# Softmax scores in two 64-row halves of the matrix array, transposed scores three head pairs behind the natural ones, and a bias product of full height

## The chip, the cores and the metric

The kernel runs on one core of one Trainium2 chip. The metric is the device time of one execution in microseconds (us), the median of several runs. The engines are TensorE (PE in the profile; its weight loads are PEld), VectorE (DVE), ScalarE (ACT), GpSimd (POOL) and SyncE (SP), which here only issues DMAs.

## The reference

Two transformer layers over x of shape 16 x 512 x 256 in fp32. Each layer modulates with scales, shifts and gates that come from a conditioning vector. Only the parts that the change touches are written out; the names are those of the reference, shortened.

```python
mod = (silu(L0_c) @ L0_wmod).reshape(16, 6, 1, -1)       # sa, ca, ga, sb, cb, gb
h = layernorm(x) * (1 + ca) + sa
q, k, v = h @ Wq.T, h @ Wk.T, h @ Wv.T                    # 16 heads of 16
scores = where(causal, q @ k.T * 16 ** -0.5, -inf)        # per batch and head: 512 x 512
x = x + ga * ((softmax(scores) @ v) @ Wo.T)
...                                                       # layer 0's ffn, layer 1's linear attention
lilora = up_aux @ (lora_up @ (lora_down @ down_aux))
h = layernorm(x) * (1 + cb) + sb
x = x + gb * (h @ W.T + b + h @ lilora.T)                 # the last stage of the kernel
```

## The kernel before, in words

The program has five phases with a barrier between them: `setup_phase` (top-k of the logits, modulations, gates, an identity matrix), `attention_phase` for the softmax layer (tiles named `soft_`), an ffn phase, `chunked_phase` for the linear attention (`lin_`), and the output phase (`out_`). The change touches the first, the second and the last.

**Softmax phase.** Each engine runs bodies b = -1 to 16, one for each of the 16 batches and two of ramp; the middle ones are a loop. A body has 8 pairs of heads p, each with 5 units u, so 40 slots. In a slot PE does the products of one unit of the natural scores (queries on partitions, tile `nat`, three PSUM banks) and one unit of the transposed scores (keys on partitions, tile `st`, two banks). DVE reads each natural unit and takes row maxima into `mcol` (`maxima`, L587). PE transposes `mcol` ("mt", L729), ACT copies it negated to `mrow` (L525) and issues a small DMA that writes it as one more row of `pack` (L529). The transposed product then yields scores with the row maximum subtracted, and ACT's exponential (`exp_unit`, L495) puts them into `pT`. POOL masks the diagonal blocks of `pT` (L471). `values` (L720) multiplies `pT` with v for four heads at once, each in its own 32 columns of the array. The transposed scores of a pair come two pairs after the natural ones (`pair_of`), the values four pairs after.

**pack.** fp32 products are made of three fp32r ones (high x high, high x low, low x high), which here lie below each other as 3 x 16 = 48 rows (`ROWS`). `pack` has 96 such rows (`MAX_ROW`): a pair's first head uses rows 0 to 47, its second rows 48 to 95, and the other 48 are zero. So each score product has 96 rows, or 97 with the maximum. SP fills `pack` in four groups G of four heads, 12 DMAs of 64 KB each (`fill`, L404), as soon as the transposed products of the batch before have read the group.

**Shared products.** The other PE work of a body shares two PSUM banks `gen` and stands in the table `SHARED` as (what, part, batch offset, slot): "hT" transposes of the normalised rows, "qk", "v" and "o" the projections, "nrm" and "aT" transposes of the attention output, "mt" the maxima. `ACT_STEPS` and `DVE_STEPS` say how many slots later ACT and DVE read the bank. PE waits before each until the bank's last user has been read (`bank_free`). `mt` goes between the scores and the values of a slot, the others behind the values.

**Start of the softmax phase.** SP loads the first batch (`norm.load`) and the projection weights, DVE takes statistics and splits the weights into high and low halves (L567, L569), ACT normalises, POOL fills all of `pack` with zeros and ones (L434, L437).

**Output phase.** A body makes one batch: two parts of two row tiles t. For each t, PE adds the bias by two products of height 1 (`ones`, L1812 and L1813: bias high and bias low), then six 128 x 256 products (L1816). Between the parts it transposes the next batch (L218). ACT modulates the transposed rows twice (L225, L231), DVE makes the low half (L238), multiplies with the gate (L130) and takes the statistics of the batch after next.

## Time and profile before

| | us |
|---|---|
| median of 3 runs | 2211.9 |
| lowest, highest | 2210.58, 2229.98 |
| the profiled execution | 2215.9 |
| its span, first to last instruction | 2214.1 |
| mean granted TensorE clock | 0.924 of 2.4 GHz |

Times are read from the profiled execution. In its timelines neighbouring instructions of one group are merged into one row: start, time from the first start to the last end, and behind the names the count. Matmuls are pipelined, so the pitch of PE's work is read from start to start and not from the durations. L12 is line 12 of the kernel before.

### The profile page before, as it was taken

How to read it: one execution, taken by the hardware profiler on the slowest of the kernel's cores; microseconds unless marked ns; L12 is line 12 of the kernel's file. 1: busy time of each engine (PE TensorE's matmuls, PEld its weight loads, DVE VectorE, ACT ScalarE, POOL GpSimd, SP SyncE). 2: the span in 40 equal slices, each digit the busy share in tenths (PEclk: the TensorE clock that was granted, in tenths of full speed). 3: DMA queues.
4: the chain of work that ended last, by engine and by line, in shares of the span. 5: the costliest groups of instructions: out<-in, count | busy, mean ns of one | idle time of the engine just before them, and what ended most of it. 6: DMA issues, size and time to landing. Idle time of an engine off the chain costs nothing. (4 is left out here: it accounts for less than half of the span.)

```text
span 2214.1 us, 50977 instructions
## 1 busy us (share of the span) xinstructions
PE 1966.4 (89%) x16634; PEld 1586.0 (72%) x16634; DVE 1449.5 (65%) x4213; ACT 1065.8 (48%) x2001; POOL 502.9 (23%) x719
## 2 busy tenths in 40 slices
PE   3699999999999999679799999959988889895998
PEld 2567667766666676458699999948877778784776
DVE  4677778778777887345566666646765657563565
ACT  1366666666666665334333333235544455452453
POOL 2322222222222222200011111122222222121232
PEclk7799999999999999889899999979999999997566
DMA  2444444444444444088111111011111111112232
GB/s 97 78 84 96 92 94 99 89 93 94 93 89 89 98 94 91 33 190 191 77 58 38 47 47 38 29 57 55 50 47 42 55 64 33 64 45 96 87 114 85
DMA packets 81169, 172.17 MB, mean 78 GB/s; under 512 B 19340, under 2 KB 31076, under 8 KB 80740
## 3 DMA queue, kind: packets, MB, share of 16 engines
q1 hardware_dynamic: 78948, 169.41, 30.5%
q8 instruction: 100, 1.64, 0.3%
q10 hardware_dynamic: 2048, 0.53, 0.1%
q14 instruction: 73, 0.60, 0.1%
HBM read 85.39 MB, written 33.62 MB: 54 GB/s over the span
## 5 line engine op out<-in xcount | busy, mean ns | idle before, releaser
L587 DVE CUSTOM_DVE_ANT_0 soft_nat<-soft_nat,soft_neg_mask 128x512 f32<-128x512 f32 (+3 forms) x1024 | 479.1, 515 | 145.6 <-PE soft_nat L688 131.2
L495 ACT ACTIVATE soft_pT<-soft_st 128x512 f32<-128x512 f32 x640 | 375.2, 599 | 319.2 <-PE soft_st L706 317.5
L471 POOL TENSOR_SCALAR_AFFINE_SELECT soft_pT<-soft_pT 128x256 f32<-128x256 f32 (+1 forms) x384 | 176.9, 482 | 618.6 <-ACT soft_pT L495 579.5
L706 PE MATMUL soft_st<-soft_pack 97*128 97x512 f32 (+3 forms) x1024 | 292.0, 347 | 26.8 <-DMA soft_pack<-soft_mrow 25.1
L688 PE MATMUL soft_nat<-soft_pack 96*128 96x512 f32 (+3 forms) x1024 | 281.7, 337 | 12.3 <-DVE soft_mcol L587 10.9
L688 PEld LDWEIGHTS soft_nat<-soft_pack 96*128 96x128 f32 x1024 | 175.2, 192 | 58.3 <-issue 25.8
L706 PEld LDWEIGHTS soft_st<-soft_pack 97*128 97x128 f32 x1024 | 166.7, 192 | 50.8 <-DMA soft_pack<-soft_mrow 44.5
L1600 ACT ACTIVATE ffn_g<-ffn_up 128x512 f32<-128x512 f32 x128 | 76.5, 598 | 221.3 <-PE ffn_up L1643 220.9
L720 PE MATMUL soft_pv<-soft_pT,soft_vaug 128*32 128x512 f32 (+3 forms) x2048 | 166.6, 443 | 1.5 <-ACT soft_oT L515 1.5
L952 POOL TENSOR_SCALAR_AFFINE_SELECT lin_pT<-lin_pT 128x512 f32<-128x512 f32 x128 | 78.6, 635 | 338.7 <-ACT lin_pT L977 338.7
L1065 DVE TENSOR_TENSOR lin_pT<-lin_st,lin_tri 128x512 f32<-128x512 f32 x128 | 82.2, 684 | 95.0 <-PE lin_st L1146 93.5
L587 DVE DVE_READ_ACCUMULATOR2_ANT soft_mcol<- 128x1 f32 x1024 | 144.2, 141 | 0.0
L1656 PE MATMUL ffn_down<-ffn_w_hi,ffn_g_hi 128*128 128x256 f32 x512 | 143.1, 280 | 0.0
L1656 PE MATMUL ffn_down<-ffn_w_lo,ffn_g_hi 128*128 128x256 f32 x512 | 142.9, 279 | 0.0
L1656 PE MATMUL ffn_down<-ffn_w_hi,ffn_g_lo 128*128 128x256 f32 x512 | 142.6, 278 | 0.0
L720 PEld LDWEIGHTS soft_pv<-soft_pT,soft_vaug 128*32 128x32 f32 x2048 | 54.2, 110 | 103.3 <-issue 99.7
L1622 DVE CAST ffn_g_hi<-ffn_g 128x512 fp32r<-128x512 f32 x128 | 58.9, 460 | 88.9 <-ACT ffn_g L1600 88.3
L1624 DVE TENSOR_TENSOR ffn_g_lo<-ffn_g,ffn_g_hi 128x512 fp32r<-128x512 f32 x128 | 103.2, 806 | 4.4
L1146 PE MATMUL lin_st<-lin_qT,lin_km 32*128 32x128 f32 x2048 | 82.9, 295 | 24.6 <-issue 24.6
L194 POOL TENSOR_TENSOR ffn_ln_rstd<-ffn_ln_veps,top_minus_half 128x4 f32<-128x4 f32 x16 | 16.2, 1016 | 374.8 <-DVE ffn_ln_veps L190 374.8
L1656 PEld LDWEIGHTS ffn_down<-ffn_w_hi,ffn_g_hi 128*128 128x128 f32 x512 | 96.3, 188 | 5.6
L1656 PEld LDWEIGHTS ffn_down<-ffn_w_lo,ffn_g_hi 128*128 128x128 f32 x512 | 96.1, 188 | 5.9
(234 smaller groups left out, 4489.4 us busy)
## 6 DMA issues: line engine op xcount, KB each, us to landing
soft_pack<-soft_split SPq DMA_DIRECT2D x768, 64.0 KB, 2.4
soft_ln_x<-in_x SPq DMA_DIRECT2D x16, 512.0 KB, 3.6
soft_xres<-in_x SPq DMA_DIRECT2D x16, 512.0 KB, 3.8
x_after<-soft_xres SPq DMA_DIRECT2D x16, 512.0 KB, 2.6
comp_raw<-in_b SPq DMA_DIRECT2D x32, 256.0 KB, 4.7
comp_raw<-in_a SPq DMA_DIRECT2D x32, 256.0 KB, 4.5
ffn_x<-x_after SPq DMA_DIRECT2D x16, 512.0 KB, 3.7
x_after<-ffn_x SPq DMA_DIRECT2D x16, 512.0 KB, 2.9
```

What stands on the lines that cost most here:

```text
L471: e.affine_select(out=part, in_=part, pattern=[[0, part.shape[1]], [1, P]], compare_op=ALU.is_ge, fill=0.0, base=0, channel_multiplier=-1) ...
L495: e.activation(dst, bank[:], ACT.Exp, scale=float(HD) ** -0.5).then_inc(s[f"exp{i}_done"], 1)
L587: mm = e.tensor_tensor_reduce(bank[:, at:at + keys], bank[:, at:at + keys], neg_mask[:, S - keys:S], 1.0, LOWEST, ALU.add, ALU.max, cols[: ...
L688: mm = e.matmul(bank[:, at:at + keys], pack[0:MAX_ROW, 0, hd, P * t:P * t + P], pack[0:MAX_ROW, 1, hd, 0:keys], start=(i == 0), stop=True, ...
L706: mm = e.matmul(bank[:, at:at + S - P * t], pack[0:rows, 1, hd, P * t:P * t + P], pack[0:rows, 0, hd, P * t:S], start=True, stop=True, ski ...
L720: mm = e.matmul(pv[32 * hd:32 * hd + 32, P * j:S], vaug[par][:, j, 4 * G + hd, :], pT[G % 2][:, sl, at:at + S - P * j], start=(j == 0), st ...
L952: e.affine_select(out=rows, in_=rows, pattern=[[0, T], [1, P]], compare_op=ALU.is_ge, fill=0.0, base=0, channel_multiplier=-1).then_inc(s[ ...
L1065: e.tensor_tensor(pT[part % 2][:, i, :].rearrange("p (t x) -> p t x", t=T), st[i][:].rearrange("p (t x) -> p t x", t=T), tri[:].rearrange( ...
L1146: mm = e.matmul(st[a][:, cols], km[rows, ev, c, cols], qT[rows, c, cols], start=True, stop=True, tile_position=(32 * a, 0), skip_group_che ...
L1600: e.activation(g32[:, j % 2, :], up[j % 2][:], ACT.Gelu_apprx_tanh).then_inc(s["gelu_done"], 1)
L1624: e.tensor_tensor(g[1][:, j % RING, :], g32[:, j % 2, :], g[0][:, j % RING, :].bitcast(F32), ALU.subtract).then_inc(s["g_lo_done"], 1)
L1656: mm = e.matmul(bank[:, t % 2 * D:(t % 2 + 1) * D], g[z][:, j % RING, t * P:(t + 1) * P], w2[a][:, j, :], start=(i == 0 and j == 0 and t % ...
```

## The change

1. `pack` gets two halves of 64 rows (`TILE`): a pair with even p lies in rows 0 to 47, one with odd p in rows 64 to 111, with the maximum in row 48 or 112. Each score product now has 48 or 49 rows. The zero rows are gone, and POOL writes only ones rows, with 2 memsets in place of 8.
2. The transposed scores follow three pairs behind the natural ones (`LAG = 3`) and are issued alternately with them, each with the one of the same width; the two then always lie in different halves. The values follow five pairs behind.
3. `SHARED` and the two step tables are new.
4. SP's fills stand in odd p, and in p = 1 behind the store of an earlier batch.
5. The first batch's load, statistics and normalisation and the split of the weights move into the setup phase (classes `Weights`, `Norm`).
6. In the output phase the bias is one product of 128 rows and 512 columns for a part: `pick` has ones in rows 0 and 32 and zeros elsewhere, `bias_rows` the high half in row 0 and the low half in row 32, each twice. The small weights are loaded ahead of the second batch.

The code for the linear layer inside `attention_phase` goes too; the program did not call it.

```diff
-MAX_ROW = 2 * ROWS
+TILE = 64
...
+    LAG = 3
+    SHARED = [("hT", 0, 1, 1), ("hT", 1, 1, 2), ("mt", 7, -1, 4), ("nrm", 1, -1, 6), ("mt", 0, 0, 9), ("qk", 0, 1, 9),
...
-                        bt, G = (b + 1, p // 2 - 2) if p >= 4 else (b, p // 2 + 2)
-                        if valid(bt, n):
-                            fill(bt, G)
+                    bt, q = before(b + 1, p, LAG + 2)
+                    if q % 2 == 0 and valid(bt, n):
+                        fill(bt, q // 2)
...
-            for G in range(4):
-                heads = slice(HEADS4 * G, HEADS4 * G + HEADS4)
-                e.memset(pack[0:MAX_ROW, :, heads, :].bitcast(F32), 0.0).then_inc(s["pads_set"], 1)
...
+            for i in range(2):
+                top = TILE * i + TILE // 2
+                e.memset(pack[top:top + TILE // 2, 1].bitcast(F32), 1.0).then_inc(s["pads_set"], 1)
...
+                for i in range(2):
+                    if i < len(natural):
+                        gi, t, at = natural[i]
+                        keys = P * (t + 1)
+                        top, hd = region(p, gi)
+                        rows = slice(top, top + ROWS)
+                        mm = e.matmul(nat_bank(5 * p + u)[:, at:at + keys], pack[rows, 0, hd, P * t:P * t + P],
+                                      pack[rows, 1, hd, 0:keys], start=(i == 0), stop=True, skip_group_check=True)
...
+                    if i < len(turned):
+                        gi, t, at = turned[i]
+                        top, hd = region(q, gi)
+                        rows = slice(top, top + ROWS + 1)
...
+                        mm = e.matmul(st[(5 * q + u) % len(st)][:, at:at + S - P * t], pack[rows, 1, hd, P * t:P * t + P],
+                                      pack[rows, 0, hd, P * t:S], start=True, stop=True, skip_group_check=True)
...
+            norm.load(e, 0)
+            weights.load(e, lambda i: stage[:, i])
...
+            norm.all_statistics(e, 0)
+            weights.split(e, lambda i: stage[:, i])
...
+                        e.matmul(out[par][part][:], pick[:], bias_rows[:].rearrange("p r d -> p (r d)"), start=True, stop=False,
+                                 skip_group_check=True)
...
-                            e.matmul(dst, ones[:], bias_parts[0][:], start=True, stop=False)
-                            e.matmul(dst, ones[:], bias_parts[1][:], start=False, stop=False)
```

PE in the softmax loop, two neighbouring slots of one pair, before (`nat`, `st`: natural and transposed scores; `soft_gen<-top_ident,soft_mcol`: an "mt"; REGISTER_ALU and ISA rows compute the values that waits compare with):

```order
L688 MATMUL soft_nat2<-soft_pack 128x384
L688 MATMUL soft_nat2<-soft_pack 128x128
L706 MATMUL soft_st1<-soft_pack 128x128
L706 MATMUL soft_st1<-soft_pack 128x384
L50 REGISTER_ALU
L688 MATMUL soft_nat0<-soft_pack 128x512
L50 REGISTER_ALU
L706 MATMUL soft_st0<-soft_pack 128x512
L338 ISA
L729 MATMUL soft_gen1<-top_ident,soft_mcol 72x128
```

And two such slots in the changed kernel, with the shared product between them (`soft_gen<-top_ident,soft_oT`: a "nrm"):

```order
L633 MATMUL soft_nat0<-soft_pack 128x384
L645 MATMUL soft_st1<-soft_pack 128x384
L633 MATMUL soft_nat0<-soft_pack 128x128
L645 MATMUL soft_st1<-soft_pack 128x128
L341 REGISTER_ALU
L671 REGISTER_ALU
L673 MATMUL soft_gen1<-top_ident,soft_oT 128x128 x4
L50 REGISTER_ALU
L633 MATMUL soft_nat1<-soft_pack 128x512
L50 REGISTER_ALU
L645 MATMUL soft_st0<-soft_pack 128x512
```

Natural and transposed products of one width now take turns, one for one, and the transposed unit's two products have changed places.

SP in the first body of the softmax loop, before (L404: a fill of `pack`; L387: the store of an earlier batch):

```order
L168 DMA soft_ln_x<-in_x 128x1024
L50 ISA
L396 ISA
L404 DMA soft_pack<-soft_split 16x2x512 x12
L386 REGISTER_ALU
L387 ISA
L387 DMA x_after0<-soft_xres 128x1024
```

And after (L383 is the store, L399 the fill):

```order
L168 DMA soft_ln_x<-in_x 128x1024
L382 ISA
L383 ISA
L383 DMA x_after0<-soft_xres 128x1024
L50 ISA
L392 ISA
L399 DMA soft_pack<-soft_split 16x2x512 x12
```

The body's first fill has moved behind the store. PE in the output phase, one part, before:

```order
L1812 MATMUL out_out<-out_b_hi,out_ones 128x256
L1813 MATMUL out_out<-out_b_lo,out_ones 128x256
L1816 MATMUL out_out<-out_w_hi,out_ln_h_hi 128x256 x2
L1816 MATMUL out_out<-out_w_lo,out_ln_h_hi 128x256 x2
L1816 MATMUL out_out<-out_w_hi,out_ln_h_lo 128x256 x2
L1812 MATMUL out_out<-out_b_hi,out_ones 128x256
L1813 MATMUL out_out<-out_b_lo,out_ones 128x256
```

After:

```order
L1770 MATMUL out_out<-out_bias_rows,out_pick 128x512
L1776 MATMUL out_out<-out_w_hi,out_ln_h_hi 128x256 x2
L1776 MATMUL out_out<-out_w_lo,out_ln_h_hi 128x256 x2
L1776 MATMUL out_out<-out_w_hi,out_ln_h_lo 128x256 x2
L1776 MATMUL out_out<-out_w_hi,out_ln_h_hi 128x256 x2
```

Four products of height 1 in each part have become one of height 128.

## Rows read from the trace of the kernel before

**Rows 1.** The page's granted TensorE clock in 40 slices of 55.4 us, in tenths.
```profile
PEclk7799999999999999889899999979999999997566
```

**Rows 2.** Busy time by engine (x instructions) in windows: softmax steady, output phase steady.
```profile
220.00:850.00 630.00, 599.55 (x4425) 440.24 (x4423) 493.72 (x1888) 391.15 (x795) 174.03 (x323) 0.99 0.45 93
2056.00:2187.00 131.00, 126.73 (x560) 104.22 (x560) 85.52 (x207) 66.73 (x113) 36.01 (x27) 0.65 0.25 92
```

**Rows 3.** The same window view for L587 on DVE alone, 220 to 850 us.
```profile
220.00:850.00 630.00, 378.28 (x1537) 0.99 0.45 93
```

**Rows 4.** Who waited for whom, 220 to 850 us: total us, times, longest.
```profile
PEld soft_st L706 <- DMA soft_pack<-soft_mrow: 30.4, 44, 1.8
...
DVE soft_split L633 <- ACT soft_split L543: 24.3, 49, 1.0
```

**Rows 5.** Timeline in the softmax loop, PE and one of SP: start, us, line, names, count.
```profile
300.90 0.40 PE L688 MATMUL soft_nat<-soft_pack 96*128 96x384 f32 x2
301.14 0.50 PE L706 MATMUL soft_st<-soft_pack 97*128 97x128 f32 x2
301.48 0.40 PE L688 MATMUL soft_nat<-soft_pack 96*128 96x512 f32 x1
301.71 0.40 PE L706 MATMUL soft_st<-soft_pack 97*128 97x512 f32 x1
301.95 0.28 PE L729 MATMUL soft_gen<-top_ident,soft_mcol 128*72 128x128 f32 x1
302.16 1.28 PE L720 MATMUL soft_pv<-soft_pT,soft_vaug 128*32 128x512 f32 x16
...
303.71 0.50 PE L706 MATMUL soft_st<-soft_pack 97*128 97x128 f32 x2
...
305.71 10.69 SPq L404 DMA_DIRECT2D soft_pack<-soft_split  x16
```

**Rows 6.** Timeline of PE in the linear attention, around products of 32 rows.
```profile
1599.72 0.40 PE L1215 MATMUL lin_gen<-lin_w_hi,lin_ln_h_lo 128*128 128x256 f32 x2
1600.05 1.17 PE L1146 MATMUL lin_st<-lin_qT,lin_km 32*128 32x128 f32 x32
1601.15 0.66 PE L1188 MATMUL lin_gen<-top_ident,lin_oT 128*128 128x128 f32 x4
1601.65 0.49 PE L1208 MATMUL lin_gen<-top_ident,lin_kT 128*128 128x128 f32 x3
```

**Rows 7.** Timeline of the end of the setup and the softmax phase's start.
```profile
20.54 0.48 DVE L1372 TENSOR_SCALAR top_mods<-set_pm 128x32 f32<-128x32 f32 x4 [6.39 <-PE set_pm L1396]
...
37.35 0.36 SPq L168 DMA_DIRECT2D soft_ln_x<-in_x  x1
...
44.35 3.51 POOL L434 MEMSET soft_pack<- 96x4096 f32 x1
...
56.56 3.08 DVE L244 CAST soft_ln_h_hi<-soft_ln_h 128x512 fp32r<-128x512 f32 x1
...
62.46 1.22 PE L746 MATMUL soft_gen<-soft_ln_h_hi,soft_w_hi 128*128 128x512 f32 x2 [12.71 <-DVE soft_ln_h_lo L246]
```

**Rows 8.** Timeline of the output phase: the bias products at the low clock, later at the high one; one round of ACT and DVE.
```profile
2116.56 0.58 PE L1812 MATMUL out_out<-out_b_hi,out_ones 1*128 1x256 f32 x1
...
2118.86 0.58 PE L1812 MATMUL out_out<-out_b_hi,out_ones 1*128 1x256 f32 x1
...
2122.34 0.78 ACT L225 ACTIVATE out_ln_h<-out_hT,top_mods 128x512 f32<-128x512 f32 x1 [6.25 <-PE out_hT L218]
...
2125.23 0.69 DVE L238 TENSOR_TENSOR out_ln_h_lo<-out_ln_h,out_ln_h_hi 128x512 fp32r<-128x512 f32 x1 [0.64 <-ACT out_ln_h_hi L231]
...
2129.50 0.38 PE L1812 MATMUL out_out<-out_b_hi,out_ones 1*128 1x256 f32 x1
...
2130.83 0.38 PE L1812 MATMUL out_out<-out_b_hi,out_ones 1*128 1x256 f32 x1
...
2131.89 1.28 DVE L238 TENSOR_TENSOR out_ln_h_lo<-out_ln_h,out_ln_h_hi 128x512 fp32r<-128x512 f32 x2
```

287 lines of the change are left out of this document (121 added, 166 removed), and 7 rows, old and new, of the table SHARED.

## The prediction

> **What bounds the kernel now.** I read the granted clock first, then the busy time of stretches, then who waited for whom, then PE's timeline. The clock is near full in the softmax phase (slices 3 to 16) and low only where PE is sparse, above all at the end [rows 1]. In the softmax loop PE is busy 599.6 of 630 us, DVE 493.7, ACT 391.2 [rows 2]. A body has 368 PE products (128 for scores, 128 for values, 72 for projections, 40 transposes), so 4425 products are 12.0 bodies of 52.4 us. DVE's busy time is 41.1 us of a body, ACT's 32.6. PE sets the pace: DVE and ACT idle, and what they wait for is PE.
>
> PE's body can be counted by pitch, start to start. A unit of one 512-column product costs 0.23 or 0.24, one of 384 + 128 costs 0.24 natural and 0.34 transposed [rows 5]; two of 256 I take as half of a 512 each, 0.24 together. So a pair's scores are 2 x 0.47 + 2 x 0.58 + 0.48 = 2.58 us, eight pairs 20.6. Projections: 24 x 0.235 + 48 x 0.12 = 11.4. Transposes of 128 columns go at 0.11, 40 of them 4.4. Values: from the mt at 301.95 to 303.71 are 1.76 us; less the mt (0.11) and the natural 384 + 128 (0.24) that is 1.41, eight times 11.3 [rows 5]. Sum 47.7. Of the other 4.7 us, 2.5 are PE's weight loads waiting for the maximum's row (30.4 us in 12 bodies) [rows 4].
>
> **The scores.** What speaks for two halves running together is the linear attention: 32 products of 32 rows, in four row strips, start within 1.10 us [rows 6], so each strip's turn costs 0.11 for four products, where full-height products of that width cost 0.11 each. If two 64-row halves do the same, natural and transposed products of one width cost what one costs: 2 x 0.235 + 2 x (0.18 + 0.11) + 0.24 = 1.29 a pair, 10.3 a body. That saves 10.3. The other bound is no overlap, saving 0; no row shows a 64-row product beside another, and I take the first, because the four strips are its nearest row.
>
> The Trainium skill, "TensorE: Matmul & The Clock Gate", section on packing small matmuls, gives 3.07x for four row tiles of 512 columns; by it an estimate for two is 1.5x and the scores would be about 13.4 in place of 10.3. The strips in this trace come out near 4x.
>
> **The changes of mode.** From the last two products ahead of the 32-row ones (1599.72) to the second group of transposes (1601.65) are 1.93 us. Pure pitches are 2 x 0.12, 8 x 0.11 and 4 x 0.11, so about 0.35 is the price of going to another row height and back [rows 6]. Before, only the values (32 columns) change the mode, and their 1.41 includes it. After, the shared products lie between half-height scores: 14 slots hold them without values, and slot 2 holds values and a transpose. 14 x 0.35 + 0.2 = 5.1 us a body. Lower bound 0 (half height counts as no other mode), upper 0.5 each, 7.2.
>
> The Trainium skill, "TensorEngine Tiling (Array Packing)", Key Properties, says that a change of tiling mode drains TensorE, though one of tile alone does not. The trace's 0.35 agrees; by the same rule the turns between the two halves are free.
>
> PE's floor after: 10.3 + 11.4 + 4.4 + 11.3 + 5.1 = 42.5. The wait for the maximum's row goes, as it now has six slots from mt to use instead of three.
>
> **Who is late next.** DVE does the same work: 41.1 busy, plus the 2.0 a body in which qk_lo waits for ACT's qk_hi (24.3 us in 12) [rows 2, 4]: 43.1. Both floors are nearly equal, but their load lies in different pairs, and only three natural banks lie between them. Maxima are 378.3 / 12 / 8 = 3.9 a pair [rows 3]; the other 9.6 + 2.0 us go to the pairs by `DVE_STEPS`. PE's pairs have 1.29 + 1.41 and their shared work. So for pairs 0 to 7:
> PE 4.5, 5.3, 4.5, 3.9, 4.5, 5.8, 6.7, 6.7
> DVE 5.8, 4.5, 5.7, 6.2, 4.4, 4.6, 6.8, 6.1
> The larger of each pair add up to 46.8. Three banks smooth some of it; waits across engines and short low-clock stretches add some. I take 47.5, between 43.1 and 50.5 (each of the three engines, now 75 to 90% busy, losing its waits in turn). ACT's exponentials have only two banks.
>
> The change also moves SP's first fill of a body behind the store, which waits for POOL's add, which stands behind the masks of slots 5 to 9. Twelve DMAs take 12/16 of 10.7 = 8.0 us to issue [rows 5]. They begin about 3 us after slot 9 and are needed at slot 20, in my sum 13.8 us after slot 9 (1.9 for its mt and qk, then 5.7 and 6.2). That is just in time; at PE's own floor (10.3) it would not be, which bars a body much under 45.
>
> Gain 52.4 - 47.5 = 4.9, over 15.5 bodies (in body 0 three pairs have no transposed partner): 76 us. At the end, after the last natural unit, 15 transposed units remain instead of 10: +3.
>
> **The start.** Load, statistics, normalisation and the split move into the setup phase. DVE has 6.4 us of idle time there before the modulations [rows 7]. The moved DVE work (4 statistics, 8 passes over the weights) is about 6.5 us and may push them by 2 or 3; the gates' chain at the end of the setup has its own waits for PE and absorbs that: cost 0, at worst 6. The phase then begins with the transposes at 37.4 instead of SP's load at 37.35 [rows 7]. POOL's two memsets have 4096 elements a row like the 3.51 us one, and a DVE cast beside a memset takes 3.08 [rows 7]. I let each of the two casts that PE waits for be held to the end of a memset, at 41.1 and 44.9; the low half takes 0.69 as in [rows 8], and the first projection starts at 45.8 instead of 62.46. Gain 16.7, between 10.7 (setup 6 longer) and about 21 (casts not held).
>
> **The output phase.** 560 products at 40 a body are 14 bodies in 131 us: 9.36 each, at a clock of 0.65 [rows 2]. A row tile costs 2.30 at the low clock and 1.33 at the high one [rows 8]; six products are 6 x 0.21 or 6 x 0.12 of it, so the two height-1 products with their changes of mode cost 1.02 or 0.62. After, one 512-column product a part costs 0.43 or 0.24. PE's body goes from 4 x 2.30 + 1.7 = 10.9 to 2 x (0.43 + 12 x 0.21) + 1.7 = 7.6 (low), from 6.2 to 4.2 (high). Next late: the ring part 0 (3.0), first transposes (1.2), ACT and DVE from 2122.34 to 2125.92 (3.6), 7.8 at the low clock; DVE's own round from 2125.92 to 2133.17, 7.3 [rows 8]. I take 7.8: (9.36 - 7.8) x 16 = 25, between 12 (8.6) and 33 (7.3). The reordered weight loads hide behind the statistics: under 0.5.
>
> **Sum.** The profiled execution took 2215.9: - 76 + 3 - 16.7 - 25 = 2101. It lies 4 above the median of 2211.9, so 2097.
>
> **Rivals.**
> A. The banks smooth everything and DVE's floor rules: body 44. For it: DVE seldom idles when PE is ahead; against: the late fill. 2097 - 15.5 x 3.5 = 2043.
> B. The coupling costs more (the fill late, ACT's two banks, overlap of 1.5x only): body 49.5, 2128. For it: three engines at equal floors; against: in most pairs one of PE and DVE has 0.8 us or more to spare.
> C. The halves do not run together, so the change doesn't do what it says: PE 52.8, body 53.5 with the switches unpaid. 2097 + 15.5 x 6 = 2190. Against: the strips.
> D. Slower: the clock. In the output phase, where PE streams sparsely, the granted clock is 0.65 of full [rows 1, 2]. Half-height products with a pause at each change of mode could bring the softmax loop there. At the low level every pitch doubles, and a body takes some 79 us. Decisive from 28% of the loop's time at the low level: body 56.3, 2097 + 15.5 x 8.8 = 2233, 1% over the median. At 35%, body 58.5: 2097 + 15.5 x 11 = 2267. Against: the linear attention, with its 32-row strips, keeps 0.8 to 1.0 [rows 1].
>
> **How the numbers follow.** Forecast 0.57, A 0.13, B 0.22, C 0.05, D 0.03. The range takes A and B and the bounds of the start (6) and the output phase (13) beyond B: 2040 to 2160. A change of 1% is about what a measurement can tell from none. Faster by over 1% are the forecast, A and B, 0.92; within 1% C, 0.05; slower D, 0.03.
>
> **What would show it.** Right: natural and transposed products starting within 0.02 us of each other; a body of 46 to 49 us; PE's share of the loop under 95% and DVE's near 87%; no wait for the maximum's row; the first projection near 46 us; output bodies of 7.3 to 8. Wrong: start-to-start of 0.23 between the two halves (C), a clock under 0.9 in slices 3 to 15 (D), PE waiting for `soft_pack<-soft_split` at slot 20 (B), or a setup phase several us longer.

## The result: slower, against the forecast

The changed kernel took 2253.9 us (median of 4 runs, 2244.8 to 2256.2) against 2211.2 for the kernel before in the same session: ratio 1.021, 95% interval 1.014 to 1.028. The forecast was 2097 and faster, its range ended at 2160. Sign and range were both missed.

Three phases changed, and they went different ways. Phase marks from the traces, before and after:

| | before | after | difference |
|---|---|---|---|
| first score product, us | 79.1 | 64.2 | - 14.9 |
| from it to the last gated rows of the softmax phase | 853.9 | 949.7 | + 95.8 |
| a softmax body (mean of bodies 3 to 14) | 52.3 | 57.3 | + 5.0 |
| from the output phase's first statistics (end of them) to the end | 169.8 | 132.7 | - 37.1 |
| span | 2214.1 | 2253.5 | + 39.4 |

Bodies 3 to 14 make 60.1 of the 95.8 us. The first three bodies make 16.0, and the last body and the end of the phase the other 19.7. All bodies and stops below are counted in the profiled execution of each run.

The granted clock by slices, where [rows 1] had the same view. The softmax phase (slices 3 to 16) has fallen from almost all nines to eights and nines, and the output phase at the end has risen from 5 and 6 to 7 to 9:

```profile
PEclk7788999888899888877989999997999999999798
```

Windows of after: the softmax loop, in place of the first of [rows 2], then the output phase. Columns: window, its length, busy us (x instructions) of PE, PEld, DVE, ACT, POOL, granted clock, DMA share, GB/s.

```profile
220.00:850.00 630.00, 538.83 (x4050) 333.97 (x4048) 457.17 (x1738) 356.17 (x727) 165.12 (x297) 0.91 0.40 86
2130.00:2250.00 120.00, 79.32 (x539) 74.08 (x537) 94.08 (x226) 74.88 (x124) 40.88 (x31) 0.90 0.34 121
```

PE no longer fills the softmax loop: it is busy 538.8 of 630 us, at a clock of 0.91 where it was 0.99. DVE and ACT are idle for longer too. No engine is the bound by its busy time; they wait for one another. The waits of after (engine, line, names, who released it: total us in the window, times, longest), beside [rows 4]:

```profile
DVE soft_nat L554 <- PE soft_nat L633: 126.6, 103, 2.2
...
PEld soft_nat L633 <- DVE soft_mcol L554: 54.1, 94, 1.9
...
PE soft_gen L673 <- ACT soft_oT L495: 46.1, 44, 1.6
...
PE soft_nat L633 <- DVE soft_mcol L554: 18.3, 20, 1.7
...
PE soft_nat L633 <- DMA soft_pack<-soft_split: 9.3, 6, 1.7
```

The wait for the maximum's row is gone, as forecast. A wait that the forecast did not have stands in its place, and is larger: PE at L673, the transposes for `nrm`, waits for ACT's copy of the values' bank (L495), 44 times, 46.1 us in 11 bodies.

PE's timeline of after shows both the step that was right and the one that was not (start, us, engine, line, names, tile; in brackets the idle time ahead and who ended it):

```profile
359.73 0.63 PE L686 MATMUL soft_gen<-soft_ln_h_lo,soft_w_hi 128*128 128x512 f32 x2
360.29 0.50 PE L633 MATMUL soft_nat<-soft_pack 48*128 48x512 f32 x1
360.29 0.50 PE L645 MATMUL soft_st<-soft_pack 49*128 49x512 f32 x1
360.63 0.33 PE L633 MATMUL soft_nat<-soft_pack 48*128 48x384 f32 x1
360.63 0.33 PE L645 MATMUL soft_st<-soft_pack 49*128 49x384 f32 x1
360.80 0.22 PE L633 MATMUL soft_nat<-soft_pack 48*128 48x128 f32 x1
...
360.86 0.44 PE L633 MATMUL soft_nat<-soft_pack 48*128 48x512 f32 x1
361.51 0.50 PE L645 MATMUL soft_st<-soft_pack 49*128 49x512 f32 x1 [0.21 <-ACT soft_pT L480]
...
365.24 0.40 PE L686 MATMUL soft_gen<-soft_ln_h_lo,soft_w_hi 128*128 128x512 f32 x1
365.57 0.49 PE L633 MATMUL soft_nat<-soft_pack 48*128 48x512 f32 x1
...
366.08 0.22 PE L645 MATMUL soft_st<-soft_pack 49*128 49x128 f32 x1
...
366.13 0.60 ACT L480 ACTIVATE soft_pT<-soft_st 128x512 f32<-128x512 f32 x1 [1.19 <-PE soft_st L645]
366.63 0.59 ACT L495 ACTIVATE soft_oT<-soft_pv 128x512 f32<-128x512 f32 x1
...
367.36 0.30 PE L673 MATMUL soft_gen<-top_ident,soft_oT 128*128 128x128 f32 x1 [1.06 <-ACT soft_oT L495]
...
372.25 0.49 PE L633 MATMUL soft_nat<-soft_pack 48*128 48x512 f32 x1 [1.66 <-DMA soft_pack<-soft_split]
```

The reader is to see four things. Natural and transposed products start together (360.29, 360.63): the halves overlap. At 366.08 PE has finished slot 16, and the `nrm` products would be next; ACT comes to the copy only at 366.63, behind the exponential of slot 15, and PE stands still for 1.06 us. At 372.25 it is the fill that is late (slot 20). And at 361.51 the transposed product starts 0.65 us behind its natural partner, as its bank waits for an exponential, but only 0.21 us of that is idle time in the trace, since the natural product was still in flight. Such hidden waits count in no list of PE's own idle time.

The stops and the low clock go together. Bodies 3 to 14 of after have 20 stretches at the low level. Each has a stop of PE in the 6 us ahead of it, in 19 of them one of 1.0 us or more, most often the `nrm` wait, the late fill or the wait for the natural bank at slot 3.

### The profile page after: what moved, and what is told of

Same layout as the page of the kernel before. It is cut to its first block and busy times, and to the rows that moved or that the text cites. A ratio compares the mean times of both kernels' runs of the same rounds, so it can differ in the third digit from the quotient of the medians.

```text
span 2253.5 us, 50778 instructions
## 1 busy us (share of the span) xinstructions
PE 1906.8 (85%) x16538; PEld 1452.0 (64%) x16538; DVE 1446.3 (64%) x4213; ACT 1065.5 (47%) x2001; POOL 495.9 (22%) x717
## 5 line engine op out<-in xcount | busy, mean ns | idle before, releaser
L480 ACT ACTIVATE soft_pT<-soft_st 128x512 f32<-128x512 f32 x640 | 365.9, 598 | 389.0 <-PE soft_st L645 381.1
L458 POOL TENSOR_SCALAR_AFFINE_SELECT soft_pT<-soft_pT 128x256 f32<-128x256 f32 (+1 forms) x384 | 183.5, 506 | 704.5 <-ACT soft_pT L480 704.5
L633 PE MATMUL soft_nat<-soft_pack 48*128 48x512 f32 (+3 forms) x1024 | 292.4, 386 | 39.6 <-DVE soft_mcol L554 23.1
L645 PE MATMUL soft_st<-soft_pack 49*128 49x512 f32 (+3 forms) x1024 | 296.8, 388 | 8.8 <-ACT soft_pT L480 8.6
L633 PEld LDWEIGHTS soft_nat<-soft_pack 48*128 48x128 f32 x1024 | 178.6, 205 | 146.0 <-DVE soft_mcol L554 71.2
L660 PE MATMUL soft_pv<-soft_pT,soft_vaug 128*32 128x512 f32 (+3 forms) x2048 | 200.2, 518 | 0.0
L645 PEld LDWEIGHTS soft_st<-soft_pack 49*128 49x128 f32 x1024 | 178.3, 206 | 27.4 <-ACT soft_pT L480 22.3
L660 PEld LDWEIGHTS soft_pv<-soft_pT,soft_vaug 128*32 128x32 f32 x2048 | 59.5, 122 | 121.4 <-issue 121.3
L673 PE MATMUL soft_gen<-top_ident,soft_oT 128*128 128x128 f32 x256 | 48.1, 319 | 72.0 <-ACT soft_oT L495 72.0
```

Of the source, the lines that this page charges most:

```text
L458: e.affine_select(out=part, in_=part, pattern=[[0, part.shape[1]], [1, P]], compare_op=ALU.is_ge, fill=0.0, base=0, channel_multiplier=-1) ...
L480: e.activation(dst, bank[:], ACT.Exp, scale=float(HD) ** -0.5).then_inc(s[f"exp{i}_done"], 1)
L633: mm = e.matmul(nat_bank(5 * p + u)[:, at:at + keys], pack[rows, 0, hd, P * t:P * t + P], pack[rows, 1, hd, 0:keys], start=(i == 0), stop= ...
L645: mm = e.matmul(st[(5 * q + u) % len(st)][:, at:at + S - P * t], pack[rows, 1, hd, P * t:P * t + P], pack[rows, 0, hd, P * t:S], start=Tru ...
L660: mm = e.matmul(pv[32 * hd:32 * hd + 32, P * j:S], vaug[par][:, j, 4 * G + hd, :], pT[G % 2][:, sl, at:at + S - P * j], start=(j == 0), st ...
```

## The experiments

Four numbers are used for each run: the ratio of its median to that of the kernel before; the body (mean of bodies 3 to 14); the stops (idle time ahead of PE's products, in a body); and the low time (us of a body in which the trace grants 0.5, 1.2 GHz, not 1.0, 2.4 GHz). At the low level PE takes twice as long, so about half the low time is lost (in after PE is busy for 9.7 of the 10.5 us). Runs were taken in several sessions, in which the median of the kernel before lay between 2203 and 2213 us. So runs of different sessions are compared by their ratios or by their phases.

| run | median us | ratio (95%) | body | stops | low time |
|---|---|---|---|---|---|
| before | 2211 | | 52.3 | 2.5 | 1.1 |
| after | 2254 | 1.021 (1.014 to 1.028) | 57.3 | 8.2 | 10.5 |
| e1_copy | 2221 | 1.006 (1.004 to 1.009) | 55.4 | 5.8 | 11.1 |
| e2_fill | 2238 | 1.014 (1.009 to 1.019) | 55.4 | 7.1 | 7.4 |
| e3_both | 2192 | 0.992 (0.989 to 0.995) | 53.4 | 4.6 | 8.2 |
| e4_onehalf | 2493 | 1.128 (1.122 to 1.134) | 72.9 | 3.7 | 37.3 |
| e6_start_out | 2172 | 0.986 (0.981 to 0.991) | 52.2 | 2.5 | 0.9 |
| e7_tune | 2188 | 0.991 (0.988 to 0.994) | 53.8 | 4.7 | 9.7 |
| e8_filler | 2182 (1 run) | | 54.8 | 4.0 | 8.2 |
| e9_full | 2200 | 0.998 (0.995 to 1.001) | 54.1 | 2.5 | 4.3 |
| e10_spread | 2164 | 0.983 (0.979 to 0.987) | 52.5 | 3.4 | 3.4 |
| e11_short | 2174 (1 run) | | 52.6 | 4.2 | 7.7 |
| e12_onehalf | 2450 (1 run) | | 69.9 | 1.5 | 35.3 |
| e13_lag2 | 2194 | 0.996 (0.993 to 0.999) | 54.2 | 4.1 | 8.2 |
| e14_grouped_mt | 2175 | 0.984 (0.981 to 0.988) | 52.5 | 3.8 | 3.1 |
| e15_tall | 2165 | 0.980 (0.977 to 0.984) | 52.5 | 3.9 | 2.8 |
| e16_spread_tall | 2158 | 0.977 (0.973 to 0.980) | 52.0 | 3.5 | 2.0 |
| e17_shortexp | 2117 (1 run) | | 49.6 | 2.8 | 2.3 |
| e18_shortboth | 2062 (1 run) | | 46.0 | 1.0 | 0.0 |

### The two misplaced waits

e1_copy moves ACT's copy two slots earlier:

```diff
-                        if u == 0:
-                            bg, first = before(b, p, LAG + 4)
+                        if u == 3:
+                            bg, first = before(b, p, LAG + 3)
```

> Edit on the changed kernel: ScalarE's copy of pv into oT, which the nrm products read, is made at unit 3 of the pair before instead of unit 0 of the odd pair, two slots earlier. Theory 1 (a missed wait): the table puts nrm one slot behind that copy, so TensorE stands still about 1.1 us four times a body (4.4 of a body's 57.3 us). With the copy earlier that wait goes, and with it some of the low-clock stretch behind it: body 51.5 to 53.5, whole time 2254 - 15.5 x 4 to 6 = 2160 to 2190. Rival (the clock): the granted clock falls because half-height products stream sparsely, whatever waits there are; then the wait's time comes back elsewhere, the granted clock stays near 0.90 and the whole time stays above 2230. Rival (the bound): another engine sets the body, and the nrm gap moves to another wait of TensorE: above 2230 with a clock that is unchanged and other gaps grown by 4 us a body.

The `nrm` wait is gone from the list, but the run gained only 33 us, half of the least that was expected (64). It lies between the ranges of the theory and of the rivals. Two reasons show. The low time did not fall (11.1). And a shorter loop made the late fill worse: its stop at slot 20 grew from 1.4 to 2.1 us a body (in the list from 9.3 us to 21.6).

```profile
PE soft_nat L633 <- DMA soft_pack<-soft_split: 21.6, 11, 2.5
```

e2_fill issues SP's fill ahead of the store, and e3_both makes both edits:

```diff
+                    bt, q = before(b + 1, p, LAG + 2)
+                    if q % 2 == 0 and valid(bt, n):
+                        fill(bt, q // 2)
                     if p == 1 and valid(b - 2, n):
                         store(b - 2)
...
-                    bt, q = before(b + 1, p, LAG + 2)
-                    if q % 2 == 0 and valid(bt, n):
-                        fill(bt, q // 2)
```

> Edit on the changed kernel: SyncE issues its fill of pack ahead of the store and the gate's load instead of behind them. Theory (the late fill of the prediction): TensorE waits 1.4 us at slot 19/20 of a body for the DMA of the fill, so 1 to 1.4 us a body go, and the low-clock stretch behind that gap shortens too: 2254 - 15.5 x 1 to 2.5 = 2215 to 2238. Rival: the packed heads are late because the qk_lo split that the fill reads is late (qk 1 stands at slot 14 now, 10 before), not because SyncE stands behind the store: then nothing changes, 2245 to 2260.

> Both edits of e1_copy and e2_fill together on the changed kernel. If the two waits are independent: the sum of the two gains, about 2254 - 80 - 25 = 2150 (2125 to 2175), body near 51, granted clock of the softmax loop back to 0.95 or more. If they hide one another, or one bound stands behind both: no better than the better one of the two alone. If the clock itself is the cause: above 2220.

e2_fill gained 16 us, as its theory said, at the lower end. Together the two edits gave 62, more than 33 + 16. The fill's stop that e1_copy had made worse is gone too (under 0.1 us at slot 20 in e3_both), whereas e2_fill had left the `nrm` waits as they were, 1.07 us each. They turn a loss of 2% into a gain of 1%. But e3_both missed its own range (2125 to 2175) and its body of 51: its low time is 8.2 us a body.

### Is the overlap real, and what does the height do to the clock?

e4_onehalf (on the changed kernel) and e12_onehalf (on e3_both) put all heads into the same rows; e9_full (on e3_both) gives every head 96 rows, half of them zero, as before:

```diff
-    pack = m.sb("pack", [P, 2, HEADS // 2, S], F32R)
+    pack = m.sb("pack", [P, 2, HEADS, S], F32R)
...
-        return TILE * (p % 2), 2 * (p // 2) + gi
+        return 0, 2 * p + gi
```

e9_full has both of these changes and takes its products over twice the rows:

```diff
-                        rows = slice(top, top + ROWS)
+                        rows = slice(top, top + 2 * ROWS)
...
-                        rows = slice(top, top + ROWS + 1)
+                        rows = slice(top, top + 2 * ROWS + 1)
```

> Edit on the changed kernel: all eight pairs of heads lie in rows 0 to 48 of the array, none in rows 64 to 112; order, waits, table and number of products are those of the changed kernel. It takes the overlap of the two halves away and nothing else. Theory (the halves do overlap, worth 10.3 us a body of TensorE's time, of which some lies in what are waits now): natural and transposed products start 0.23 us apart instead of 0.00, body 57.3 + 6 to 10 = 63 to 67, whole time 2254 + 15.5 x 6 to 10 = 2345 to 2410. With denser streaming the granted clock of the loop rises towards 0.97, which would hold it to about 60 (2300). Rival (the overlap is worth nothing, for the body is set by waits on other engines): below 2280.

> Edit on e3_both: all heads in rows 0 to 48, as in e4_onehalf. Beside e9_full (the same order and waits, full-height products, low clock in 4.3 us of a body) it shows whether the height of the products alone moves the granted clock: TensorE streams as densely in both. Theory (it does): low clock in over 20 us of a body, body 66 to 72, whole time 2390 to 2480. Rival (the low clock of e4_onehalf, 31 us of a body, came from its stops at the nrm products, which are gone here): low clock under 10 us of a body, body 60 to 62, whole time 2300 to 2330.

> Edit on e3_both: every head lies in rows 0 to 47 with rows 48 to 95 zero and the maximum's row at 96, as in the kernel before, so the scores are full-height products without overlap and without changes of mode at the shared products; table, lag and waits are those of e3_both. TensorE's floor: 20.6 in place of 10.3 for the scores, and 5.1 less for changes of mode: + 5.2. Theory (the halves are worth having, by what they save less the changes of mode and less what the lower clock costs): with the granted clock back at 0.98, stretches of 4.1 us a body are won back, and stops of up to 4 are filled by the longer scores, so body 51 to 54 and whole time 2165 to 2210: about even with e3_both. Rival (the halves' saving is real time whatever else): body 57 to 58.6, 2250 to 2275.

Without the overlap a plain slot takes 0.57 us where 0.34 did, and e4_onehalf is 239 us slower than after, above the expectation: of the 15.5 us more in its body, 13.4 are the clock (half of 26.8 us more low time). The pair e12_onehalf and e9_full shows the clock's part best, as both have the order, table and lag of e3_both. Two windows each, first of e12_onehalf, then of e9_full (columns as above):

```profile
220.00:850.00 630.00, 616.08 (x3309) 419.39 (x3309) 380.92 (x1419) 295.39 (x594) 135.62 (x243) 0.75 0.32 70
330.00:360.00 30.00, 30.00 (x115) 18.59 (x116) 16.00 (x62) 10.15 (x21) 5.08 (x10) 0.50 0.38 88
```

```profile
220.00:850.00 630.00, 600.13 (x4280) 434.64 (x4283) 482.33 (x1829) 378.71 (x771) 175.70 (x314) 0.96 0.41 90
330.00:360.00 30.00, 28.34 (x195) 20.71 (x195) 23.40 (x88) 17.55 (x37) 9.85 (x17) 0.94 0.43 99
```

From 330 to 360 us PE of e12_onehalf is busy for 30.00 of 30 us and is granted 0.50 all the while. With 96-row products it is busy for 28.34, and granted 0.94. So it isn't standing still that keeps the clock low there. The same work in products of 48 and 49 rows has 35.3 us of low time a body, with 96 and 97 rows 4.3. A stop seems to start a low stretch in both runs, but a shorter one is enough in e12_onehalf (the longest stop near the start of a stretch was 0.2 to 1.3 us, in e9_full 0.8 to 1.4), and the clock then stays low for longer: up to 47.8 us, against 6.8 in e9_full. Two things differ between these runs: the height of the score products, and the changes of mode between them and the full-height products, which e9_full has only at the values. Which of the two keeps the clock low isn't shown. The Trainium skill, "TensorE: Matmul & The Clock Gate", section on the HAM clock gate, says that the gate goes by how busy TensorE has been. By that rule e12_onehalf, busy all through that window in the trace, would be at the high level; it is at the low one, and the measurement decides.

With the halves side by side (e3_both) the low time is 8.2, twice that of e9_full. The totals differ by 8 us in the halves' favour (13 by the ratios), but that isn't the worth of the halves: the first score product of e9_full comes 12.9 us later (77.4 against 64.5), as its memsets of `pack` take 20.8 us. From there to the last gated rows e9_full takes 877.2 us and e3_both 881.0. Bodies 3 to 14 are 0.7 us shorter each with the halves, 8 us in all, and the last body and the end of the phase 11 us longer, with 44.4 us at the low level against 3.4. So on this table the halves gave the softmax phase nothing. On paper it was 10.3 less 5.1, 5.2 us a body.

e8_filler asked whether the clock falls because PE stands still. It repeats a transposed product twice ahead of the natural wait, in six slots:

```diff
+                    for _ in range(2):
+                        e.matmul(st[(5 * q + u) % len(st)][:, at:at + S - P * t], pack[rows, 1, hd, P * t:P * t + P],
+                                 pack[rows, 0, hd, P * t:S], start=True, stop=True, skip_group_check=True)
```

> Edit on e3_both: at slots 3, 4, 5, 6, 21 and 22, ahead of the wait for the natural bank, TensorE does the first transposed product of the unit twice more (it is overwritten by the same product behind it, so nothing is left out). Twelve products of 384 or 512 columns, some 2.6 us a body at the high clock, of which a part lies in the stops of slots 3, 6, 21 and 22. Theory (the granted clock falls where TensorE has stood still): the low-clock stretches, 8.2 us of a body, shrink to under 4, which gives 2 us back; body 52.5 to 54, whole time 2175 to 2205. Rival (the clock falls with half-height products whatever the stops are): the stretches stay at 8 us or more and the body grows by 1.5 to 2.6 us: 2215 to 2235.

Its low time is 8.2, unchanged, and its body 1.4 us longer, close to what the rival said. The whole time (2182) is the theory's. It came out below e3_both only because the linear attention phase of this one run was 20 us shorter (560.6 against 581.1), which the edit doesn't touch; with the 20 us it would be 2202, still the theory's range. One run's total is a poor witness for one phase. And the test is not clean: the stops of slots 3, 6 and 22 went, but at slot 0 of five of the twelve bodies stood a new stop of 2.6 to 3.6 us that e3_both doesn't have, and the sum of stops fell only from 4.6 to 4.0. So it doesn't show what the clock does where PE stands still for less.

### The side parts alone

e6_start_out is the kernel before with the new setup and output phases.

> Edit on the kernel before: it keeps its softmax loop, its table and its heads of 96 rows, and takes only the changed kernel's setup phase (weights, statistics and normalisation of the first body moved there) and its output phase (bias of both halves in one product). Theory (the two side parts of the change are independent gains of about 15 and 37 us, and the softmax loop alone makes the changed kernel slower): 2212 - 52 = 2160, between 2150 and 2172. Rival (the side parts' gains are partly an effect of the phases around them, or the earlier start is lost in the first bodies): 2172 to 2195.

By its ratio it gains 1 to 2%, some 32 us, at the edge of theory and rival. In the profile the output phase takes 134.6 us (169.8 before) and the first score product comes at 70.4 (79.1; 64.2 in after), as GpSimd's eight memsets of `pack`, 22 us, stay. Its softmax phase takes 851.5 us (853.9 before). So the side parts gain, and the softmax loop alone made the changed kernel slower.

### Where the shared products stand

e7_tune mends the remaining stops of e3_both one by one:

```diff
-              ("nrm", 3, -1, 26), ("v", 1, 1, 26), ("mt", 4, 0, 29), ("aT", 0, -1, 29), ("qk", 2, 1, 31), ("aT", 1, -1, 31),
+              ("nrm", 3, -1, 26), ("v", 1, 1, 26), ("mt", 4, 0, 29), ("aT", 0, -1, 29), ("aT", 1, -1, 31), ("qk", 2, 1, 31),
...
-    STATISTICS = (12, 14, 17, 19)
+    STATISTICS = (9, 12, 17, 21)
```

> Edit on e3_both: aT 1 ahead of qk 2 at slot 31, ScalarE's copy of v one slot earlier, VectorE's statistics at slots 9, 12, 17 and 21 instead of 12, 14, 17 and 19. These are the places of e3_both's remaining stops of TensorE: slot 34 (0.85 us a body), slot 26 (0.45), slots 21 and 22 (0.98) of 4.8 in all. Theory (the rest is placement too): 1 to 2 us a body less, with some of the low-clock stretch behind slot 21: 2192 - 15.5 x 1.0 to 2.5 = 2153 to 2177. Rival (VectorE is the bound and the stops only move): 2185 to 2200, with new stops of the same sum at other slots.

The rival held. The stops moved (a new one of 1.1 us at slot 31, where qk 2 now waits for aT 0's bank) and their sum stayed: 4.7.

e10_spread lays the shared products out anew, and e14_grouped_mt takes the maxima's transposes (mt) out of the values' slots again:

```diff
+    SHARED = [("hT", 0, 1, 0), ("mt", 7, -1, 2), ("hT", 1, 1, 3), ("nrm", 1, -1, 5), ("mt", 0, 0, 7), ("qk", 0, 1, 10),
+              ("mt", 1, 0, 12), ("nrm", 2, -1, 15), ("mt", 2, 0, 17), ("qk", 1, 1, 18), ("mt", 3, 0, 22), ("v", 0, 1, 23),
+              ("qk", 2, 1, 24), ("nrm", 3, -1, 25), ("mt", 4, 0, 27), ("v", 1, 1, 28), ("aT", 0, -1, 29), ("aT", 1, -1, 31),
+              ("mt", 5, 0, 32), ("qk", 3, 1, 33), ("o", 0, -1, 35), ("nrm", 0, 0, 36), ("mt", 6, 0, 37), ("o", 1, -1, 38)]
```

> Edit on e3_both: the shared products are spread out again, at most one of the long ones in a slot (the changed kernel puts them in bursts of up to 3 us at slots 9, 14, 24, 26, 31, 34, 36, 39), with the maxima's transposes beside the values, and VectorE's statistics at slots 8, 12, 14 and 21. It has two more changes of mode a body (+ 0.7 us). Theory (a burst outlasts the three natural banks, VectorE idles in it and is late behind it, where TensorE then stops and the granted clock falls): stops of 4.7 us a body fall to 2 to 3 and low-clock stretches from 8.2 to under 5: body 49.5 to 52, 2192 - 15.5 x 1.4 to 4 = 2130 to 2170. Rival (the placing of the shared products does not matter, the loop is bound by VectorE, ScalarE and the clock): 2180 to 2215.

> Edit on e10_spread: the maxima's transposes (mt) go from the slots of the values, where a full-height product now stands between half-height ones and the 32-column ones, to the slots of other shared products (3, 8, 13, 18, 23, 28, 33, 38); qk 0 at 8, qk 1 at 13 and nrm 2 at 18 go with them, statistics at 9, 12, 16 and 20. Theory (changes of mode are the missing 2 us: a slot with mt and values takes 1.86 to 1.90 us, one with values alone 1.65, and merging saves a round trip of about 0.42 as well for nrm 2): body 1.5 to 2.3 us less than e10_spread's, whole time 2164 - 15.5 x 1.5 to 2.3 = 2128 to 2141. Rival (the loop is bound by VectorE, whose floor is 43, with its coupling through three banks): the saving turns into stops, which grow from 3.4 by 1 to 2 us a body: 2152 to 2170.

e10_spread gained 28 us over e3_both (20 by the ratios; its softmax phase is 27 us shorter). Low time (3.4) and whole time came out as the theory of bursts said; the stops (3.4) and the body (52.5) missed its ranges. e14_grouped_mt was to save 1.5 to 2.3 us a body more in changes of mode. It saved some (a slot of values takes 1.65 us where it took 1.86 with an mt) and lost them again: the body stayed at 52.5. That is the rival's side, but not its numbers: the listed stops grew by 0.4 us only, the hidden waits by 1.0 (2.7 to 3.7), and the whole time of 2175 lies above its range. Its timeline shows to whom, in three slots without shared products:

```profile
387.91 0.39 PE L633 MATMUL soft_nat<-soft_pack 48*128 48x512 f32 x1
387.91 0.40 PE L645 MATMUL soft_st<-soft_pack 49*128 49x512 f32 x1
388.14 0.60 ACT L480 ACTIVATE soft_pT<-soft_st 128x512 f32<-128x512 f32 x1 [1.33 <-PE soft_st L645]
388.14 0.34 PE L633 MATMUL soft_nat<-soft_pack 48*128 48x384 f32 x1
...
388.79 0.44 PE L645 MATMUL soft_st<-soft_pack 49*128 49x384 f32 x1 [0.31 <-ACT soft_pT L480]
...
389.19 0.50 PE L633 MATMUL soft_nat<-soft_pack 48*128 48x512 f32 x1
...
389.77 0.18 PEld L645 LDWEIGHTS soft_st<-soft_pack 49*128 49x128 f32 x1 [0.40 <-ACT soft_pT L480]
```

PE has done a unit of both kinds in 0.23 us (387.91 to 388.14) and then has to wait: 0.65 us for the transposed half of the next, 0.58 for the one after that. ACT needs 0.60 for each exponential, and there are two transposed banks.

e13_lag2 keeps the lag of two pairs and the table of the kernel before, and adds only the halves (the table is left out here):

```diff
-    LAG = 3
+    LAG = 2
...
-        return TILE * (p % 2), 2 * (p // 2) + gi
+        return TILE * (p // 2 % 2), 4 * (p // 4) + 2 * (p % 2) + gi
```

> Edit on the changed kernel: the halves and the products side by side stay, but the transposed scores follow by two pairs again, with the table of shared products, the steps of ScalarE and VectorE and the copy of pv placed as in the kernel before (pairs 0, 1, 4, 5 of a body lie in the lower half, 2, 3, 6, 7 in the upper, so pairs two apart are always in different halves). It is the kernel before with new setup and output phases and nothing new in the softmax loop but the halves. Theory (the halves gain and the new table loses): TensorE waits for the maximum's row as before or a little more (2.5 to 3.5 us a body), for VectorE in light pairs some 2 more, and has short low-clock stretches; body 49 to 51.5 instead of 52.2, whole time 2172 - 15.5 x 0.7 to 3 = 2125 to 2161. Rival (side by side, half-height products gain nothing here, since VectorE, the three natural banks and the granted clock take it back wherever the shared products stand): 2165 to 2210, clock of the loop 0.90 to 0.93.

The rival again: 0.996, low time 8.2, and weight loads that wait for the maximum's row for 33.9 us in the window, as in [rows 4]. This is the plainest test of the halves, beside e6_start_out, which has the same side parts, lag and table and no halves. The halves cost 1.0% (0.996 against 0.986, and the intervals don't touch): the softmax phase takes 886.2 us in place of 851.5, with 8.2 us of low time a body in place of 0.9 and stops of 4.1 in place of 2.5. So the table of after isn't the only thing at fault: the halves lose on the old one too. The new lag does away with the wait for the maximum's row, which stays here; lag and table weren't tested apart.

### Who holds the body?

e11_short, e17_shortexp and e18_shortboth take work from VectorE and ScalarE. Their edits, with what they leave out told in the expectations:

```diff
+                    if t == 3:
+                        at, keys = at + 256, 256
...
-                e.activation(dst, bank[:], ACT.Exp, scale=float(HD) ** -0.5).then_inc(s[f"exp{i}_done"], 1)
+                e.activation(dst[:, 0:128], bank[:, 0:128], ACT.Exp, scale=float(HD) ** -0.5).then_inc(s[f"exp{i}_done"], 1)
...
-                for g, t, at in parts:
+                for g, t, at in parts[-1:]:
                     keys = P * (t + 1)
+                    if t == 3:
+                        at, keys = at + 384, 128
```

> Edit on e3_both: for the 512-column unit VectorE takes the maximum over the last 256 keys alone (the other 256 are left out), 16 times a body, about 4 us less of VectorE's 40. Theory (stops at slots 3, 6, 7, 21 and 22, where TensorE waits for VectorE, make up 2.3 of e3_both's body and the low-clock stretches begin behind them): these stops go and the low-clock stretches fall from 8.2 us to under 4: body 49 to 51, softmax loop 35 to 65 us shorter than e3_both's 881. Rival (half-height products bring the clock down by themselves): the stops go, the stretches stay at 8 or more, body 51 to 52.5, loop 15 to 30 us shorter.

> Edit on e14_grouped_mt: ScalarE's exponential covers only the first 128 of the 512 columns of a unit; the rest of pT is left at one, so three quarters of the exponentials are left out (some 12 us of ScalarE's 32 a body; the start grows by two memsets on GpSimd). Theory (the two transposed banks bind: TensorE waits 5 us a body for exponentials, partly behind a natural product in flight where no idle time shows): nearly all of these waits go, body 48 to 50 in place of 52.5. Rival (VectorE's maxima hold the same slots): the waits turn into waits for VectorE, body 51 to 52.5. Rival (TensorE's floor is higher than the 42.5 of the prediction): body above 52.

> Edit on e17_shortexp: VectorE's maxima shortened too: 128 columns of the 512-column units and only the second product of the other units (the other columns are left out, some 20 us of VectorE's 40 a body). Now neither engine can hold TensorE long. Theory (TensorE's floor is the predicted 42.5, low-clock stretches come on top): body 43 to 46.5, and the clock decides where. Rival (changes of mode, values or the order cost TensorE more than predicted): body 47 to 51 with few waits left.

Less VectorE alone changed little (e11_short: body 52.6, low time 7.7, the phase 12 us shorter). That is near the rival's time, but theory and rival both had the stops go, and they stayed (4.2 of 4.6), so this run doesn't tell them apart. Less ScalarE took 2.9 us off the body of e14_grouped_mt, and both together 6.5: 46.0, with stops of 1.0 and no low time in bodies 3 to 14. The window of e18_shortboth, whose softmax phase ends at 815 us, so that its last 35 us are of the next phase:

```profile
220.00:850.00 630.00, 590.72 (x4770) 369.98 (x4771) 312.73 (x1373) 269.47 (x845) 191.95 (x349) 0.98 0.48 104
```

Of its 46.0 another 2.8 are hidden waits (the transposed product of a turn behind its natural one, counted from their starts), which leaves 42.2 for PE's own work. The forecast's floor was 42.5, for a table with two slots less that change the mode.

### Rows in use, and the best version

e15_tall and e16_spread_tall give the transposed products 64 rows instead of 49:

```diff
-                        rows = slice(top, top + ROWS + 1)
+                        rows = slice(top, top + TILE)
```

Two memsets more make the added rows zero in one operand.

> Edit on e14_grouped_mt: the transposed score products take 64 rows of their half instead of 49 (rows 49 to 63 are zero in one operand, so nothing changes in the sum); the natural ones keep 48. Theory (the granted clock follows the rows that are in use): low-clock stretches a third shorter or gone, worth 0.3 to 1.5 us a body: 5 to 23 us less than e14_grouped_mt. Rival (only the pauses or the half-height form count): within 4 us of e14_grouped_mt, with the same share at the low clock.

> Edit on e10_spread: the transposed products take 64 rows of their half instead of 49, as in e15_tall. If the gain of e15_tall over e14_grouped_mt (9 us) is one of the rows in use, it shows again: 2150 to 2160, with low-clock stretches under 3.4 us a body or a shorter end of the softmax phase. If it was chance: 2160 to 2170, as e10_spread.

Both came out faster than the kernel they were made from (by 9 and by 6 us), with less low time (3.1 to 2.8, 3.4 to 2.0). The first drop is far from the third that was expected, and the intervals overlap each time, so this points one way twice and isn't settled. e16_spread_tall is the best version of the study: 2158 us, 2.4% under the kernel before and 4% under the changed one. It has both side parts, the halves, the lag of three, the early copy, the early fill, a table with at most one long product in a slot, and the taller products. Most of its gain is that of the side parts: e6_start_out alone has 0.986, e16_spread_tall 0.977. Its own softmax loop is hardly better than before's (52.0 against 52.3), and its softmax phase takes 842.3 us against 851.5 in e6_start_out.

## Why the prediction was wrong, by its own steps

**The scores: right.** A turn of both halves costs what one product costs: 0.23 us for 512 columns (387.91 to 388.14 above), 0.17 for 384 (360.63 to 360.80). That is 2x. (The row behind it said less than the prediction took from it: 32 products of 0.11 in 1.10 us are 3.2x, and "near 4x" puts the rest on changes of mode.) The estimate of 1.5x that the prediction made from the Trainium skill, "TensorE: Matmul & The Clock Gate", section on packing small matmuls, was too low for this case.

**Changes of mode: right in size.** In after the first turn behind a full-height product starts 0.33 us behind it (365.24 to 365.57) where 0.235 is the pitch, and that turn lasts 0.34 (360.29 to 360.63) where 0.23 does. With some 0.1 for the way out that is 0.3 to 0.4, forecast 0.35. The Trainium skill, "TensorEngine Tiling (Array Packing)", Key Properties, says that a change of tiling mode drains TensorE. The 0.1 us on the way into the half-height turns, and 0.1 more in the first of them, agree. In after the values stand at slots 2, 7, 12 and so on and the mt elsewhere, so the count of 14 slots holds. The table of e10_spread puts an mt between half-height scores and 32-column values, and there it costs 0.2 us each.

**PE's floor of 42.5: right.** After's body of 57.3 less 8.2 stops, 1.8 hidden waits and half of 10.5 low time leaves 42.0, or 42.4 with half of the 9.7 in which PE was busy; e18_shortboth leaves 42.2.

**"Who is late next": the step that failed.** I summed PE's and DVE's work by pair, took the larger of each (46.8) and went to 47.5 with "waits across engines and short low-clock stretches". That allowed 5.0 us above PE's floor for all waiting and the clock. They cost 15.3: 8.2 stops, 1.8 hidden waits and 5.3 for the clock. (The two rows of pairs add up to 41.9 and 44.1 where the sums beside them are 42.5 and 43.1; that is small beside the miss.) Three things were missed.
- I followed the banks' readers but not the copy that `nrm` reads. The text names the table's slots for mt, qk and the fill, and never sets nrm's (6, 16, 26, 36) against ACT's copy at 5, 15, 25, 35. One slot apart, behind an exponential, costs 1.06 us, four times a body. e1_copy took these waits away.
- A pair is too coarse. The coupling works by slot: PE does one in 0.23 to 0.34 us, ACT's exponential takes 0.60 and DVE's maxima of a 512-column unit 0.84 (0.70 and 0.14 for the read), with two and three banks between. PE runs dry after two plain slots, then comes a burst of up to 3 us in which the others idle. In the best table there are still 3.5 us of stops (e16_spread_tall), plus hidden ones. With the slow turns of before (0.48 to 0.68 a slot) this did not show.
- SP's late fill was seen, priced as "just in time" and put at nothing. The stop at slot 20 was 1.4 us a body, and e2_fill gained 16 us in all; in a faster body it costs more, as the forecast said of a body under 45 and e1_copy showed at 55.

**The clock: mechanism named, chance far too low.** Rival D had it that half-height products bring the loop to the low level, with the linear attention's 0.8 to 1.0 as evidence against, and a chance of 0.03. It happened in part: 10.5 of 57.3 us at the low level, and 8 of the 13 slices that were to show D read 8. D's "28%" is a share of the body's work and not of its time (0.28 x 31.5 = 8.8 us lost), so what compares with it is the loss: 5.3 us a body, under the 8.8 from which D was to decide alone. I had asked only whether the clock alone could turn the sign, and no rival joined it to new waits. It was the sum that did: 5.3 us a body for the clock and 10.0 for waits, against a floor 5 to 6 us under the 47.7 of before. And the two aren't apart from each other, as the low stretches of after begin behind its stops.

**The start: right. The output phase: right in direction, and too small.** First projection at 45.86 (forecast 45.8), first scores 14.9 us earlier (16.7; PE then waits 1.63 us for the first fill). Output bodies mostly take 7.2 to 7.3 us (forecast 7.8, lower bound 7.3). The gain was 37 us instead of 25, beyond the bound of 33: 32 in the bodies and 5.5 behind the last body's first bias product (15.85 to 10.32 us to the end), which the sum didn't have. Two bias products of after stand 4.63 us apart, at the high level:

```profile
2150.45 0.48 PE L1770 MATMUL out_out<-out_bias_rows,out_pick 128*128 128x512 f32 x1
...
2155.08 0.50 PE L1770 MATMUL out_out<-out_bias_rows,out_pick 128*128 128x512 f32 x1 [2.75 <-DVE out_ln_h_lo L238]
```

The term of 25 was built on the ring at the low level. In after the phase was granted 0.90 (window above), and the bodies take what DVE's own round was read to take (7.3).

**The end of the loop: too small.** I gave 3 us for 15 transposed units instead of 10. From the last natural product to the last gated rows after takes 38.9 us against 25.3, 13.6 more, and it is at the low level for 24.4 of them (6.8 before).

## What to carry to other kernels

When one engine's step is made shorter, redo the waits by the unit that its banks hold, not by the pair or the body, and write beside every moved product the slot of each copy it reads, not only of the bank it writes. A saving on an engine that feeds others through two or three banks is worth only what the others' durations for one bank allow. Where an edit moves a table and a mechanism together, test them apart: here the halves on the old table made the softmax phase 35 us longer than without them (e13_lag2, e6_start_out), and with the table, copy, fill and taller products of e16_spread_tall the halves have a phase of 842.3 us in place of 949.7.

## What the runs showed of the chip that was not expected

- A loop in which TensorE is busy for 30.00 of 30 us was granted 0.50 of its clock, with products of 48 and 49 rows (e12_onehalf); with 96 and 97 rows in the same order, 0.94 in the same window (e9_full). Low time of a body: 35.3 against 4.3 us. With two halves running side by side it was 8.2 (e3_both). The runs don't tell the height from the changes of mode that come with it.
- A wait of up to 0.65 us for a transposed bank shows as 0.2 to 0.3 us of idle TensorE, as the partner in the other half is in flight. Start-to-start distances between the two show it; lists of idle time don't.
- In after the clock fell behind stops of PE every time (20 of 20 stretches in bodies 3 to 14). In e12_onehalf, with one half alone, stops of 0.3 to 0.7 us were enough for stretches of 41 to 48 us.
- The kernel before ran between 2193 and 2231 us, and one of its untouched phases differed by 20 us between two profiled runs of kernels with the same code for it. Under 1%, phases have to be compared, not totals.
